# Sparse memory layer after a graph layer: block transposes on VectorE for the gather rows, and two TensorE transposes moved

### What does this kernel compute?

```python
x = x + gnn(layernorm(x), adj)          # relu(xn @ W_upd + mean over neighbours of xn @ W_msg + bias)
xn = layernorm(x)
q = (xn @ Wq).reshape(b, n, 8, 128) * 128 ** -0.5
# product keys: top 16 of 128 on two sides, top 16 of their 256 sums, softmax over these
kv_scores, ind = pk(xn, Wq_pk, pk_keys)            # [b, n, 8, 16] each, ind into 8 * 16384 rows
k = einsum('bnhk,bnhkd->bnhd', kv_scores, keys_table[ind])
v = einsum('bnhk,bnhkd->bnhd', kv_scores, values_table[ind])
attn = softmax(causal(einsum('bihd,bjhd->bhij', q, k)))
x = x + einsum('bhij,bjhd->bihd', attn, v).reshape(b, n, 1024) @ Wo
```

### What does the change do?

The matmul that moved indices and weights across partitions is gone, with lifted and the PSUM region it used. VectorE instead normalises the weights (even), transposes chosen in blocks of 32 by 32 (lay), and puts rows and spread together from the two halves of the blocks (take_laid). A partition now holds other tokens of the gathered tile, and the mask of the last tile follows this order; the dense head keeps a mask of its own, mask_d. Spread is cleared once, and only its diagonal blocks of 8 elements are written. ScalarE copies kv without a scale. On TensorE the last transpose of the passes of group 0 comes behind the key transpose, and that of group 4 between values and projection. Waits and buffers that served the moving matmul are gone.

```diff
-    group_of = sb("group_of", [P, GATHERS])
+    mask_d = sb("mask_d", [P, N])
     token_of = sb("token_of", [P, TOKENS])
-    in_token = sb("in_token", [P, TOKENS])
-    band_mask = sb("band_mask", [P, PER_BAND, BAND])
+    upper = sb("upper", [P, 2])
...
-    spread = sb("spread", [P, T, GATHERS, BAND])
+    spread = sb("spread", [P, T, BANDS, PER_BAND * (BAND + TOKENS)])
+    diagonal = spread[:, :, :, :].rearrange("p t j (c x) -> p (t j c) x", c=PER_BAND)
     chosen = sb("chosen", [P, 2, 2, TOPK])
-    lifted = sb("lifted", [P, 2, 2, TOKENS, TOPK])
+    turned = sb("turned", [P, 4, 2, TOPK])
+    half = sb("half", [P, 4, TOPK])
+    share = sb("share", [P, 2 * GATHERS])
...
+        pool.memset(mask_d[:, :], 0.0).then_inc(zeroed, 1)
...
+        last_tile = mask[:, N - P:].rearrange("p (g k) -> p g k", g=GATHERS)
+        pool.affine_select(out=last_tile, in_=last_tile, compare_op=ALU.is_ge, fill=LOWEST, base=0,
+                           pattern=[[-1, GATHERS], [-GATHERS, TOKENS]], channel_multiplier=1).then_inc(consts, 1)
...
-        def move(m, t0, nt):
-
-            pe.wait_ge(lifted_ready, m + (t0 + nt))
-            for q in range(2):
-                for u in range(nt):
-                    mm = pe.matmul(moved_ps[:, 2 * q + u, :], lifted[:, u, q, :, :].rearrange("p e r -> p (e r)"),
-                                   group_of[:, :], start=True, stop=True)
-            mm.then_inc(moved_ready, nt)
...
+        def lag(b, k, first):
+            if k >= 2:
+                multiply(b, k - 2)
+            elif not first:
+                multiply(b - 1, PASSES + k - 2)
         def passes(b, k0, count, first):
             for k in range(k0, k0 + count):
-
-                if k >= 2:
-                    multiply(b, k - 2)
-                elif not first:
-                    multiply(b - 1, PASSES + k - 2)
+                lag(b, k, first)
                 turn(b, k)
...
-            for t, nt in FIRST_TILES:
-                if t:
-                    pe.wait_ge(rows_ready, t)
-                    pe.wait_ge(spread_ready, t)
-                move(0, t, nt)
...
-                        mm = pe.matmul(comb_ps[j * BAND:(j + 1) * BAND, 0:2 * D], spread[:, t, g, :],
+                        mm = pe.matmul(comb_ps[j * BAND:(j + 1) * BAND, 0:2 * D],
+                                       spread[:, t, j, c * BAND:(c + 1) * BAND],
                                        got[got_no(n)][:, g, :], start=(c == 0), stop=(c == PER_BAND - 1))
...
-                k = passes(b, k, w[0], first)
+                if w[0]:
+                    k = passes(b, k, w[0] - 1, first)
+                    lag(b, k, first)
...
                 key_transpose(slot, t)
+                if w[0]:
+                    turn(b, k)
+                    k += 1
...
-                if t == 2 and not (last and h == GH - 1):
-                    pe.wait_ge(spread_ready, (s + 1) * T + 2)
-                    pe.wait_ge(rows_ready, (s + 1) * T + 2)
-                if t == 0:
-                    pe.wait_ge(spread_ready, s * T + T)
-                    pe.wait_ge(rows_ready, s * T + T)
                 scores(slot, t, qT[buf(h)])
...
-                k = passes(b, k, w[4], first)
+                if w[4]:
+                    k = passes(b, k, w[4] - 1, first)
+                    lag(b, k, first)
...
                 values(slot, t)
                 if tile is not None:
                     values_dense(c, tile)
+                if w[4]:
+                    turn(b, k)
+                    k += 1
                 project(slot, h)
                 if tile is not None:
                     project_dense(c)
-
-                if t in (1, 3) and not (last and h == GH - 1):
-
-                    move((s + 1) * T, *PAIRS[t // 2])
...
-                act.wait_ge(wsum_ready, s * T + (T if t >= 2 else 2))
-                copy(kv[:, t, :], comb_ps[:, 0:2 * D], scale=wsum[:, sum_no(h), t:t + 1]).then_inc(kv_copied, 1)
+                copy(kv[:, t, :], comb_ps[:, 0:2 * D]).then_inc(kv_copied, 1)
...
-            link(dve.tensor_reduce(group_of[:, :], ident[:, :].rearrange("p (g e) -> p g e", e=TOKENS), AX.X, ALU.add))
-            link(dve.tensor_reduce(in_token[:, :], ident[:, :].rearrange("p (g e) -> p e g", e=TOKENS), AX.X, ALU.add))
             link(dve.tensor_copy(ident_b[:, :], ident[:, :]))
             link(dve.tensor_copy(iota_f[:, :], iota_i[:, :]))
-            c = link(dve.memset(band_mask[:, :, :], 0.0))
-            after(c)
-            for i in range(PER_BAND):
-                link(dve.tensor_copy(band_mask[:, i, i * TOKENS:(i + 1) * TOKENS], token_of[:, :]))
+            after(link(dve.memset(spread[:, :, :, :], 0.0)))
+            link(dve.tensor_reduce(upper[:, :], token_of[:, :].rearrange("p (q h) -> p h q", h=2), AX.X, ALU.add))
...
+        def pairs_of(t0, nt, h):
             these = slice(t0, t0 + nt)
             link(dve.tensor_copy(top[:, 0, these, 1, :], top_i[:, these, 0, :]))
-            after(link(dve.tensor_scalar(top[:, 1, these, 1, :], top_i[:, these, 1, :], float(NKEYS), None, ALU.mult)))
+            after(link(dve.tensor_scalar(top[:, 1, these, 1, :], top_i[:, these, 1, :], float(NKEYS), float(h * ROWS),
+                                    ALU.mult, ALU.add)))
...
-        def lift(m, t0, nt, h):
-            these = slice(t0, t0 + nt)
+        def even(m, t0, nt):
             dve.wait_ge(wexp_ready, m + (t0 + nt))
             dve.sem_inc(held, 1)
+            w = chosen[:, 0:nt, 1, :]
+            after(link(dve.tensor_reduce(wsum[:, 0:nt], w, AX.X, ALU.add)))
+            after(link(dve.reciprocal(wsum[:, 0:nt], wsum[:, 0:nt])))
+            link(dve.tensor_tensor(w, w, wsum[:, 0:nt].unsqueeze(2).broadcast_to([P, nt, TOPK]), ALU.mult))
+        def lay(nt):
             after(count[0])
-
-            dve.tensor_tensor(lifted[:, 0:nt, :, :, :].rearrange("p u q e r -> p (u q) e r"),
-                              in_token[:, :].unsqueeze(1).unsqueeze(3).broadcast_to([P, 2 * nt, TOKENS, TOPK]),
-                              chosen[:, 0:nt, :, :].rearrange("p u q r -> p (u q) r").unsqueeze(2).broadcast_to(
-                                  [P, 2 * nt, TOKENS, TOPK]), ALU.mult).then_inc(lifted_ready, nt)
-            after(link(dve.tensor_reduce(wsum[:, sum_no(h), these], chosen[:, 0:nt, 1, :], AX.X, ALU.add)))
-            dve.reciprocal(wsum[:, sum_no(h), these], wsum[:, sum_no(h), these]).then_inc(wsum_ready, nt)
-
-        def take_moved(m, t0, nt, h):
-            dve.wait_ge(moved_ready, m + (t0 + nt))
-            dve.sem_inc(held, 1)
-            dve.tensor_scalar(rows[:, t0 * GATHERS:(t0 + nt) * GATHERS].rearrange("p (u g) -> p u g", u=nt),
-                              moved_ps[:, 0:nt, :], float(h * ROWS), None, ALU.add).then_inc(rows_ready, nt)
+            after(link(dve.transpose(
+                turned[:, 0:2 * nt, :, :],
+                chosen[:, 0:nt, :, :].rearrange("p u q r -> p (u q) r").unsqueeze(2).broadcast_to(
+                    [P, 2 * nt, 2, TOPK]))))
+            link(dve.tensor_scalar(half[:, 0:2 * nt, :], turned[:, 0:2 * nt, 1, :], upper[:, 1:2], None, ALU.mult))
+        def take_laid(t0, nt):
+            after(count[0])
+            low = turned[:, 0:2 * nt, 0, :].rearrange("p (u q) g -> p u q g", q=2)
+            high = half[:, 0:2 * nt, :].rearrange("p (u q) g -> p u q g", q=2)
+            w = share[:, 0:nt * GATHERS]
+            dve.scalar_tensor_tensor(
+                rows[:, t0 * GATHERS:(t0 + nt) * GATHERS].rearrange("p (u g) -> p u g", u=nt), low[:, :, 0, :],
+                upper[:, 0:1], high[:, :, 0, :], ALU.mult, ALU.add).then_inc(rows_ready, nt)
+            after(link(dve.scalar_tensor_tensor(
+                w.rearrange("p (u g) -> p u g", u=nt), low[:, :, 1, :], upper[:, 0:1], high[:, :, 1, :],
+                ALU.mult, ALU.add)))
+            m = nt * GATHERS
             dve.tensor_tensor(
-                spread[:, t0:t0 + nt, :, :].rearrange("p t (j c) m -> p (t j) c m", j=BANDS),
-                band_mask[:, :, :].unsqueeze(1).broadcast_to([P, nt * BANDS, PER_BAND, BAND]),
-                moved_ps[:, 2:2 + nt, :].rearrange("p u (j c) -> p (u j) c", j=BANDS).unsqueeze(3).broadcast_to(
-                    [P, nt * BANDS, PER_BAND, BAND]), ALU.mult).then_inc(spread_ready, nt)
+                diagonal[:, t0 * GATHERS:t0 * GATHERS + m, 0:TOKENS],
+                token_of[:, :].unsqueeze(1).broadcast_to([P, m, TOKENS]),
+                w.unsqueeze(2).broadcast_to([P, m, TOKENS]), ALU.mult).then_inc(spread_ready, nt)
...
-            dve.tensor_tensor_reduce(out=neg_d[:, 0:n], in0=score_d_ps[:, 0:n], in1=mask[:, N - n:N], scale=-1.0,
+            dve.tensor_tensor_reduce(out=neg_d[:, 0:n], in0=score_d_ps[:, 0:n], in1=mask_d[:, N - n:N], scale=-1.0,
...
+                    even(m, t0, nt)
                     sum_rows(nt)
-                    lift(m, t0, nt, h + 1 if h < GH - 1 else 0)
+                    lay(nt)
...
```

(51 more changed lines are left out.)

### What did one profiled run look like?

The page is one execution under the profiler, slowest core; times in us unless marked ns, Lnnn a source line. Parts: engine busy times, 40 slices in busy tenths (PEclk is TensorE's granted clock), DMA queues, the critical chain, the costliest instruction groups (busy, mean ns, idle before and its releaser), DMA issues.

```text
span 9083.0 us, 179526 instructions
## 1 busy us (share of the span) xinstructions
PE 7878.3 (87%) x51232; PEld 6137.2 (68%) x51232; DVE 7108.3 (78%) x30205; ACT 4886.8 (54%) x14163; POOL 6820.4 (75%) x7177
## 2 busy tenths in 40 slices
PE   5988888888888888888888888898888888889898
PEld 4766667667666766766667666676766766667676
DVE  7787787777878778787787877878778787787875
ACT  3555555555555555555555555464555555555554
POOL 5777777777777777777777777777777777777777
PEclk7999999999999999999999999999999999999998
DMA  4555555555555555555555555555555555555554
GB/s 133 170 171 165 168 168 170 168 167 167 172 165 167 171 166 168 170 167 166 166 172 166 168 169 168 168 171 168 169 166 169 168 166 170 172 162 171 162 179 146
DMA packets 445970, 1516.75 MB, mean 167 GB/s; under 512 B 123760, under 2 KB 141552, under 8 KB 379248
## 3 DMA queue, kind: packets, MB, share of 16 engines
q0 software_dynamic: 344064, 939.98, 33.8%
q1 hardware_dynamic: 100848, 564.37, 17.1%
HBM read 1499.66 MB, written 4.19 MB: 166 GB/s over the span
## 4 chain that ended last, share of the span: by engine, by line
POOL 49%; issue 18%; PE 16%; DVE 15%; ACT 1%; DMA 1%; POOLq 0%; DVEq 0%; SPq 0%; ACTq 0%
POOL got L391 49%; PE dense_ps L523 6%; DVE wide L1214 4%; PE comb_ps L664 3%; DVE hits L1178 2%; DVE chosen L1109 2%; PE wideT_ps L509 2%; DVE onehot L1104 1%; PE front_ps L463 1%; DVE onehot L1097 1%; PE score_ps L499 1%; DMA got<-in_table,rows 1%; DVE lifted L1117 1%; PE score_ps L548 1%; PE front_ps L467 1%
## 5 line engine op out<-in xcount | busy, mean ns | idle before, releaser
L391 POOL DMA_INDIRECT got<-in_table,rows x7168 | 6818.5, 951 | 2245.6 <-issue 2168.4
L523 PE MATMUL dense_ps<-tab,wideT 128*128 128x256 f32 x16384 | 4030.5, 390 | 10.6 <-ACT kv_d L725 9.4
L523 PEld LDWEIGHTS dense_ps<-tab,wideT 128*128 128x128 f32 x16384 | 3053.3, 195 | 669.9 <-issue 265.1
L1214 DVE SCALAR_TENSOR_TENSOR wide<-const_ps,rank,expo 128x128 f32<-128x128 f32 x8192 | 2299.3, 343 | 1357.6 <-PE wideT_ps L509 1039.4
L790 ACT ACTIVATE expo<-sim_d,shift 128x128 f32<-128x128 f32 x8192 | 2598.9, 394 | 128.8 <-DVE wide L1214 127.9
L725 ACT ACTIVATE wideT<-wideT_ps 128x512 f32<-128x512 f32 x2048 | 1212.9, 592 | 676.6 <-PE wideT_ps L509 669.9
L509 PE MATMUL wideT_ps<-ident,wide 128*128 128x128 f32 x8192 | 1255.4, 276 | 265.7 <-ACT wideT L725 243.1
L509 PEld LDWEIGHTS wideT_ps<-ident,wide 128*128 128x128 f32 x8192 | 1023.3, 143 | 534.4 <-issue 286.3
L664 PE MATMUL comb_ps<-got,spread 128*32 128x256 f32 x14336 | 1031.5, 436 | 135.6 <-DMA got<-in_table,rows 107.8
L664 PEld LDWEIGHTS comb_ps<-got,spread 128*32 128x32 f32 x14336 | 469.6, 122 | 587.7 <-issue 245.1
L725 ACT ACTIVATE kv<-comb_ps,wsum 128x256 f32<-128x256 f32 x448 | 210.4, 470 | 909.3 <-PE comb_ps L664 909.1
(11 more groups left out here) (167 smaller groups left out, 7386.0 us busy)
## 6 DMA issues: line engine op xcount, KB each, us to landing
tab<-in_dense SPq DMA_DIRECT2D x512, 1024.0 KB
got<-in_table,rows POOLq DMA_INDIRECT x7168, 2.7
adj_i<-in_adj SPq DMA_DIRECT2D x16, 1024.0 KB
x_in<-in_x SPq DMA_DIRECT2D x16, 256.0 KB, 6.4
out<-fin SPq DMA_DIRECT2D x16, 256.0 KB, 6.0
tab<-in_wqpk_t SPq DMA_DIRECT2D x1, 512.0 KB, 10.5
tab<-in_keys_t SPq DMA_DIRECT2D x1, 512.0 KB, 14.8
wq_sb<-in_wq SPq DMA_DIRECT2D x1, 512.0 KB, 13.5
```

Of the source, the lines that this page charges most:

```text
L391: pool.indirect_dma_start(out=got[got_no(n)][:, g, :], out_offset=None, in_=table, in_offset=bass.IndirectOffsetOnAxis(ap=rows[:, t * GATH ...
L523: mm = pe.matmul(dense_ps[:, v * 2 * D:(v + 1) * 2 * D], wideT[k % 2][:, (2 * u + v) * P:(2 * u + v + 1) * P], tab[(k // CHUNK) % 2][:, (2 ...
L1214: last = dve.scalar_tensor_tensor(wide[k % 2][:, 2 * u + v, :], count_ps[:, v, :], rank1[:, 2 * half + v, key:key + 1], expo[k % 2][:, 2 * ...
```

### How long did it take before?

| | before |
|---|---|
| runs, median (lowest to highest) | 9083.97 us (9080.26 to 9106.01) |
| the profiled execution's span | 9083.0 us |
| TensorE busy | 7878.3 us, 87% |
| TensorE weight load busy | 6137.2 us, 68% |
| VectorE busy | 7108.3 us, 78% |
| ScalarE busy | 4886.8 us, 54% |
| GpSimd busy | 6820.4 us, 75% |
| indirect gathers | 7168, 939.98 MB, 33.8% of 16 DMA engines |
| chain that ended last, by engine | POOL 49%, issue 18%, PE 16%, DVE 15% |

### What did the forecast say?

The prediction took GpSimd to bound the kernel, with 8986.9 us of gathers and issue gaps in a span of 9083.0 us. It summed 9084 − 2 − 19 = 9063 us, between 9048 and 9082 us.

### Faster or slower?

The edit hardly moved the run time (-0.14%).

| | before | after |
|---|---|---|
| median of 20 runs (lowest to highest) | 9079.64 us (9075.23 to 9106.01) | 9067.64 us (9064.73 to 9070.79) |
| ratio, 95% interval | | 0.9986 (0.998 to 0.9992) |
| the profiled execution's span | 9083.0 us | 9062.7 us |
| TensorE busy | 7878.3 us | 7566.2 us |
| VectorE busy | 7108.3 us | 7011.5 us |

The kernel is faster by 12.0 us, 0.14%.

A forecast was written before the change was run, and what follows sets the result against it.

The forecast's parts named there:

- 2 us at the start: First combination on GpSimd: it comes perhaps 2 us sooner, ending the longest wait for a free buffer, 12.1 us.
- 19 us of vanished waits of GpSimd: GpSimd's waits for rows and buffers after the first gather: expected to mostly go, 17 to 20 us, 19 in the sum.
- GpSimd bounds this kernel.: Whole kernel: GpSimd's gathers and issue gaps fill 8986.9 us of a span of 9083.0 us.
- Some 130 us less on VectorE: VectorE's whole work gets some 130 us shorter, with five small operations a pair added, 200 us in all.
- 8986.9 us of gathers and issue gaps: GpSimd's 7168 gathers, 6818.5 us, plus issue gaps, 2168.4 us, claimed untouched by the diff.
- The other 17.6 us of waits for rows and 7.0 us for buffers: GpSimd's remaining waits: should mostly go as VectorE and TensorE run ahead and rows come sooner, 17 to 20 us.
- The first gather about as early, the first combination perhaps 2 us sooner: Start: the first gather's chain loses TensorE's trip, clearing spread adds about as much; the first combination comes perhaps 2 us sooner.
- The risk that new VectorE work between SBUF tiles holds up GpSimd: GpSimd's descriptor writing: 10 ns more a gather would be 72 us, giving 9135 us; slower by over 0.3% had 0.06.

### Why was the prediction right in its time and wrong in its reason?

The prediction said 9063 us (9048 to 9082), within 0.3% at 0.66, from 2 us at the start and 19 us of vanished waits of GpSimd. Measured: 9067.64 us against 9079.64 us, ratio 0.9986 (0.998 to 0.9992): a gain of 12.0 us where 21 us were forecast. The main cause of the 12 us is another: VectorE's operation lifted had both inputs in SBUF, and an indirect gather of GpSimd that began while it ran took up to 0.5 us longer. In the trace before, 136 gathers began under lifted and took 24.9 us more in all; the change deletes lifted, and its new spread brings 5.5 us back. Put back into the changed kernel with nobody reading its output, an operation of lifted's form made it 9089.65 us; with the first input in PSUM instead, 9070.87 us. Of the 18.8 us between the two, the gathers' time in the traces (6823.7 and 6805.0 us) has 18.7.

- **"GpSimd bounds this kernel."** Right. It gathers from the first slots to the end, and 300 us less TensorE work and 97 us less VectorE work are seen in the time only as slack: TensorE's waits for gathers went from 107.8 to 703.5 us. (Some 130 us less on VectorE had been forecast; the small operations added took 234 us and not 200.) That is also why the change could not give more than a few tenths of a per cent.
- **8986.9 us of gathers and issue gaps, "which nothing in the diff touches".** Wrong, and this is the step that failed first. 6818.5 us of gathers were read as a constant, 7168 times 951 ns. The median was 947 ns and the longest 1462 ns: 37.0 us of the sum were the excess of 291 gathers, all but one begun under a VectorE operation, and 24.9 us of it lay under lifted. After the change the excess is 20.7 us, and the gathers 6799.2 us.
- **The other 17.6 us of waits for rows and 7.0 us for buffers "should mostly go", 17 to 20 us.** Wrong. One wait of 10.0 us at slot 4 was real and stayed (10.7 us after). The others were 25 and 23 entries of 0.30 us, the gap of every gather that waits for nothing. All waits together were 77.2 us before and 81.6 us after.
- **The first gather about as early, the first combination perhaps 2 us sooner.** Nearly. The first gather begins at 44.3 instead of 43.0 us; clearing the spread buffer at the start takes 2.19 us of VectorE. Slot 3, whose wait ends with the first combination, begins 2.0 us sooner, as forecast. Slot 4 keeps only 1.3 us of that, since its wait for rows grew from 10.0 to 10.7 us.
- **The risk that new VectorE work between SBUF tiles holds up GpSimd, against which the steady mean gather of 951 ns was said to speak.** The mechanism is real and was already at work; the evidence against it was a mean beside no median. The new spread, 0.43 us with two SBUF inputs, does hold up 37 gathers by over 50 ns, 5.5 us in all; lifted's 24.9 us outweigh it. That the sizes of the vanished waits (17 to 20 us) and of the shorter gathers (19.3 us in the traces) are alike is chance.
- **The order on TensorE** was given no weight, rightly: with both transposes back in their old places the changed kernel took 9065.22 us, ratio 0.9982 (0.9973 to 0.9992).

Was lifted's removal enough by itself? Not in the form that was tried first: the old kernel's way to the rows through VectorE and TensorE had little to spare beside GpSimd's. With lifted given an input in PSUM, which removes the conflict, but made 0.4 us a pair later, the gathers were 27.9 us shorter, GpSimd waited 60.0 us longer for rows, and the kernel took 9114.81 us against 9080.97. With some 0.8 us a pair then taken from spread, the moving matmul kept, it took 9073.53 us against 9082.38 (ratio 0.9991, 0.9982 to 1.0), with the gathers 24.5 us shorter. So the gain comes from the gathers, and it shows only where the rows come in time; the change did both at once. How much the old kernel would have gained with a conflict-free lifted of the same length stays open: one operation that did it slowed the weight loads of the moving matmul from a median of 192 ns to 329 ns and took 9203.53 us against 9091.62, which does not tell.

### What carries over to other kernels?

When GpSimd's gathers set the time, look at the spread of their durations, not at the mean: if the maximum is far over the median, look in the timeline at what VectorE runs as the long ones begin, and try that operation with one input in PSUM. A wait of exactly the engine's issue gap (0.30 us here) is no wait. And before relief on one engine is counted, see how close the next one stands: here 0.4 us a pair turned 28 us less of gathers into a kernel 34 us slower.

### What did the runs show of the hardware?

- A VectorE operation with two SBUF inputs holds up an indirect gather that begins under it, up to 0.5 us under an operation of 0.69 us, while one with an input in PSUM does not, however long (0 of 329 under the 1.81 us onehot), and neither does a sum of 1.81 us with one input, in SBUF (0 of 335). The Trainium skill, SBUF — State Buffer, section Who interferes with whom, states that a VectorE instruction with two SBUF inputs contends with a GpSimd instruction that reads SBUF; the runs agree, 91 of 146 gathers against 0 of 139 when only the input's memory was changed.
- The hold lasts until the operation ends: each of the 86 gathers that lifted lengthened by over 50 ns ended 0.81 to 0.82 us after lifted did, and so did the 91 under the operation put back and the 37 under the new spread. The first 0.13 us of the gather run beside the operation. An operation of T us thus costs a gather at most T less 0.13 us, by an estimate from these ends.
- The other way the effect is small: gathers already running when lifted began kept their 0.95 us, and lifted took over 700 ns instead of 692 only where a gather began within 0.05 us of its start, at most 766 ns; with one input in PSUM the same operation never took more than 693.
- Two SBUF inputs are not the only case: hits, an operation of 0.34 us in the dense head with one tensor of f32 and two scalars a partition from SBUF and bf16 out, lengthened 36 of 435 gathers by over 50 ns, at most by 129 ns.
- VectorE's block transpose of 128 by 128 elements took 311 ns, and reading the stationary operand of an f32 matmul at every fourth word made its load 329 instead of 192 ns (medians).
